# A transformer block on one core: GpSimd, not ScalarE, rounds the modulated LayerNorm rows to half precision

**Profile.** One profiled execution on the slowest core, in us unless ns is written; L12 is line 12 of the kernel. 1 busy time (PEld: TensorE's weight loads), 2 busy tenths in 40 slices (PEclk: granted clock), 3 DMA queues, 4 the chain that ended last, 5 costly groups with the idle time before them and its releaser, 6 DMA issues.

```text
span 922.2 us, 12755 instructions
## 1 busy us (share of the span) xinstructions
PE 869.9 (94%) x4178; PEld 414.4 (45%) x4178; DVE 479.6 (52%) x489; ACT 466.5 (51%) x544; POOL 222.4 (24%) x166
## 2 busy tenths in 40 slices
PE   1984889999999999999999999999999999999998
PEld 1831444444444445544444444544444444444443
DVE  4968655898788700058888617885122212122112
ACT  7969766788888811138888611323321311320320
POOL 2443240222222200022222321233321321320330
PEclk9987899999999999999999999999999999999999
DMA  8955102205222100012221221232001001002001
GB/s 299 340 91 146 57 1 69 56 14 139 68 68 69 34 1 0 0 36 80 81 74 40 78 117 68 70 100 103 0 23 46 0 12 57 0 0 68 0 0 45
DMA packets 19612, 58.83 MB, mean 64 GB/s; under 512 B 3824, under 2 KB 5744, under 8 KB 17920
## 3 DMA queue, kind: packets, MB, share of 16 engines
q1 hardware_dynamic: 19584, 58.46, 20.3%
HBM read 53.52 MB, written 4.93 MB: 63 GB/s over the span
## 4 chain that ended last, share of the span: by engine, by line
PE 52%; issue 9%; DVE 2%; POOL 0%; ACT 0%; DVEq 0%; POOLq 0%; ACTq 0%
PE bank L1120 20%; PE lora_bank L1137 10%; PE bank L933 7%; PE bank L935 7%; PE bank L934 7%; DVE lora_bank L668 1%; PE bank L1067 1%; DVE weights_region L672 1%; POOL constants_region L363 0%; PE lora_bank L980 0%; ACT down_weights_region L459 0%; DVE dequant_region L658 0%; DVE scratch_region L821 0%; PE lora_bank L982 0%; POOL x_region L376 0%
## 5 line engine op out<-in xcount | busy, mean ns | idle before, releaser
L381 POOL TENSOR_TENSOR hidden_region<-scratch_region,hidden_region 128x512 f32 x112 | 147.7, 1319 | 514.9 <-ACT hidden_region L482 514.9
L821 DVE SCALAR_TENSOR_TENSOR scratch_region<-bank,scratch_region 128x512 f32<-128x512 f32 x112 | 77.3, 690 | 289.7 <-PE bank L1120 146.1
L1120 PE MATMUL bank<-x_region,dequant_region 128*128 (+1 forms) x896 | 194.2, 379 | 0.6 <-DVE scratch_region L821 0.6
L933 PE MATMUL bank<-x_region,weights_region 128*128 128x512 f16 x448 | 169.9, 379 | 7.1 <-DVE weights_region L672 7.1
L934 PE MATMUL bank<-x_region,weights_region 128*128 128x512 f16 x448 | 169.8, 379 | 0.0
L935 PE MATMUL bank<-x_region,weights_region 128*128 128x512 f16 x448 | 169.8, 379 | 0.0
L482 ACT ACTIVATE hidden_region<-scratch_region 128x512 f32 (+1 forms) x112 | 70.7, 631 | 164.1 <-DVE scratch_region L821 163.9
L628 DVE SCALAR_TENSOR_TENSOR dequant_region<-dequant_region 128x1536 f32<-128x1536 f32 x70 | 143.9, 2055 | 2.4 <-ACT dequant_region L437 0.7
L1120 PEld LDWEIGHTS bank<-x_region,dequant_region 128*128 x896 | 87.6, 98 | 106.3 <-issue 1.0
L437 ACT ACTIVATE dequant_region<-dequant_region 128x1536 f32<-128x1536 f32 (+1 forms) x68 | 105.6, 1558 | 0.0
L437 ACT ACTIVATE dequant_region<-z_region 128x1536 f32<-128x1536 int32 (+1 forms) x61 | 96.6, 1590 | 10.4 <-DVE x_region L628 5.1
(11 more groups left out here) (113 smaller groups left out, 843.9 us busy)
## 6 DMA issues: line engine op xcount, KB each, us to landing
dequant_region<-in_scales_m SPq DMA_DIRECT2D x28, 384.0 KB, 5.3
z_region<-in_codes_m SPq DMA_DIRECT2D x9, 768.0 KB, 6.7
z_region<-in_codes_a SPq DMA_DIRECT2D x4, 1024.0 KB, 7.7
z_region<-in_x SPq DMA_DIRECT2D x8, 512.0 KB, 4.1
weights_region<-in_x SPq DMA_DIRECT2D x8, 512.0 KB, 3.3
weights_region<-gates SPq DMA_DIRECT2D x16, 256.0 KB, 3.6
out<-weights_region SPq DMA_DIRECT2D x16, 256.0 KB, 2.0
down_weights_region<-in_codes_m SPq DMA_DIRECT2D x5, 768.0 KB, 6.5
```

The costliest lines, as they stand in the source:

```text
L381: pool.tensor_tensor(dst[:, 1], hidden_row[:, s], dst[:, 0], ALU.subtract).then_inc(hid_lo, 1)
L821: dve.scalar_tensor_tensor(hidden_row[:, s], up_bank[s], scale, hidden_row[:, s], ALU.mult, ALU.mult)\
L933: pe.matmul(dst, lhs[0], rhs[0], start=first, stop=False)
L1120: last = pe.matmul(bk.rearrange("p (t n) -> p t n", t=4), F_gu[:, 2 * i + s, g, k * P:(k + 1) * P], h2T[:, bass.ds(4 * tg, 4), a, k], star ...
```

**Old kernel.**

| what | value |
|---|---|
| time, median of 3 runs | 922.35 us (922.34 to 923.96) |
| the profiled execution's own time | 924.01 us |
| its span in the trace | 922.2 us |
| TensorE (PE) busy | 869.9 us, 94% |
| VectorE (DVE) busy | 479.6 us, 52% |
| ScalarE (ACT) busy | 466.5 us, 51% |
| GpSimd (POOL) busy | 222.4 us, 24% |
| rounding on ScalarE (L472), 16 times | 1.056 to 1.058 us each |
| subtraction on GpSimd (L376), 16 times | 2.121 to 2.946 us each |

**Task.**

```python
mod = (silu(c) @ wmod).reshape(8, 6, 1, 512)           # sa, ca, ga, sb, cb, gb
h = layernorm(x) * (1 + ca) + sa                       # first LayerNorm, x is 8 x 256 x 512
q, k, v = lin_lora(h, dequant(codes_attn[i]), ...)     # i = 0, 1, 2; 4-bit codes with scales
x1 = h + lin_lora((q + k + v) / 3, dequant(codes_attn[3]), ...)
d = lin_lora(silu(lin_lora(x1, gate)) * lin_lora(x1, up), down)   # 512 -> 1792 -> 512
x = x + ga * (x1 + d)
h = layernorm(x) * (1 + cb) + sb                       # second LayerNorm
x = x + gb * ((silu(h @ W_gate.T) * (h @ W_up.T)) @ W_down.T)
```

**Modification.** The rounding copy of `hmod` leaves ScalarE's `ln_modulate` and becomes a `tensor_copy` on GpSimd, just ahead of the subtraction that was there. GpSimd now waits for the modulation itself, and then for its own copy. The wait for the LoRA transfer, whose source lies where the first half-precision rows go, moves from ScalarE to GpSimd.

```diff
-            def ln_low(L, b, dst, hmod):
+            def ln_halves(L, b, dst, hmod):
+                pool.wait_ge(ln_mod, L + 1)
+                view4 = dst[:, bass.ds(2 * b, 2)].rearrange("p j a k n -> p a k j n")
+                pool.tensor_copy(view4[:, 0], hmod.rearrange("p k (j n) -> p k j n", j=2)).then_inc(ln_hi, 1)
                 pool.wait_ge(ln_hi, L + 1)
-                view4 = dst[:, bass.ds(2 * b, 2)].rearrange("p j a k n -> p a k j n")
                 pool.tensor_tensor(view4[:, 1], hmod.rearrange("p k (j n) -> p k j n", j=2), view4[:, 0],
                                    ALU.subtract).then_inc(ln_lo, 1)
...
             ln_first(0)
             ln_first(1)
-            ln_low(0, 0, hT, hmod1)
-            ln_low(1, 1, hT, hmod1)
+            pool.wait_ge(lora_out, 64)
+            ln_halves(0, 0, hT, hmod1)
+            ln_halves(1, 1, hT, hmod1)
...
-            def ln_modulate(L, b, kind, dst, hmod):
+            def ln_modulate(L, b, kind, hmod):
                 act.wait_ge(ln_T, L + 1)
                 wait(act, ln_lo, L)
                 for k in range(KT):
...
                 last.then_inc(ln_mod, 1)
-                act.wait_ge(ln_mod, L + 1)
-                view4 = dst[:, bass.ds(2 * b, 2)].rearrange("p j a k n -> p a k j n")
-                act.activation(view4[:, 0], hmod.rearrange("p k (j n) -> p k j n", j=2), ACT.Copy).then_inc(ln_hi, 1)
...
                     if i == 4 and u > 1:
-                        if u == 2:
-                            act.wait_ge(lora_out, 64)
-                        ln_modulate(u - 2, u - 2, 0, hT, hmod1)
+                        ln_modulate(u - 2, u - 2, 0, hmod1)
```

More of the change, by code:

```diff
@@ L392, in _ @@
             ln_first(1)
-            ln_low(0, 0, hT, hmod1)
-            ln_low(1, 1, hT, hmod1)
+            pool.wait_ge(lora_out, 64)
+            ln_halves(0, 0, hT, hmod1)
+            ln_halves(1, 1, hT, hmod1)
             ln_first(2)
             for b in range(2, 5):
-                ln_low(b, b, hT, hmod1)
+                ln_halves(b, b, hT, hmod1)
             ln_first(3)
             for b in range(5, NB):
-                ln_low(b, b, hT, hmod1)
+                ln_halves(b, b, hT, hmod1)
             with pool.Fori(0, HALF) as m:
@@ L408, in _ @@
                 ln_power(4 + b, 2)
-                ln_low(NB + b - 1, b - 1, h2T, hmod2)
+                ln_halves(NB + b - 1, b - 1, h2T, hmod2)
             def group(tg):
@@ L416, in _ @@
             group(0)
-            ln_low(2 * NB - 1, NB - 1, h2T, hmod2)
+            ln_halves(2 * NB - 1, NB - 1, h2T, hmod2)
             with pool.Fori(1, TG) as tg:
@@ L495, in _ @@
                     if i == 4 and u > 1:
-                        if u == 2:
-                            act.wait_ge(lora_out, 64)
-                        ln_modulate(u - 2, u - 2, 0, hT, hmod1)
+                        ln_modulate(u - 2, u - 2, 0, hmod1)
                     if i == 6:
                         attn_high(u - 1)
-            ln_modulate(2, 2, 0, hT, hmod1)
+            ln_modulate(2, 2, 0, hmod1)
             for i in range(3):
@@ L509, in _ @@
                 act.activation(M1T[:, ht, 0], fold_bank[ht], ACT.Copy, scale=MS / (3.0 * WS * WS)).then_inc(m_hi, 1)
-            ln_modulate(3, 3, 0, hT, hmod1)
+            ln_modulate(3, 3, 0, hmod1)
             def x1_high(tg, k):
@@ L520, in _ @@
             x1_high(0, 1)
-            ln_modulate(4, 4, 0, hT, hmod1)
+            ln_modulate(4, 4, 0, hmod1)
             x1_high(0, 2)
@@ L525, in _ @@
             x1_high(1, 0)
-            ln_modulate(5, 5, 0, hT, hmod1)
+            ln_modulate(5, 5, 0, hmod1)
             x1_high(1, 1)
@@ L531, in _ @@
             x1_high(1, 3)
-            ln_modulate(6, 6, 0, hT, hmod1)
+            ln_modulate(6, 6, 0, hmod1)
             x1_high(2, 0)
             x1_high(2, 1)
-            ln_modulate(7, 7, 0, hT, hmod1)
+            ln_modulate(7, 7, 0, hmod1)
             x1_high(2, 2)
@@ L601, in _ @@
             with act.Fori(1, NB) as b:
-                ln_modulate(NB + b - 1, b - 1, 8, h2T, hmod2)
+                ln_modulate(NB + b - 1, b - 1, 8, hmod2)
             def group(tg):
@@ L613, in _ @@
             group(0)
-            ln_modulate(2 * NB - 1, NB - 1, 8, h2T, hmod2)
+            ln_modulate(2 * NB - 1, NB - 1, 8, hmod2)
             with act.Fori(1, TG) as tg:
```

**Predicted.** TensorE was taken to bound the kernel from the first product to the end; 1.0 us gained in decoding less 0.5 us lost at the last token group made 922.35 about 921.9 us, range 920.4 to 923.7 us.

**After the run.** New time over old: 1.0047, so close to no change.

| | before | after |
|---|---|---|
| time, median | 923.30 us (922.34 to 924.16, 5 runs) | 927.51 us (926.87 to 928.09, 5 runs) |
| ratio to before | | 1.0047 (95% interval 1.0032 to 1.0062) |
| the profiled execution's own time | 924.01 us | 926.87 us |
| its span in the trace | 922.2 us | 925.1 us |
| VectorE busy | 479.6 us | 484.2 us |

The kernel became slower by 0.47%, some 4.3 us.

What follows compares the result with a forecast made beforehand.

Steps and rivals of the forecast that it cites:

- The step that failed: Second LayerNorm: TensorE never waits for the rows, ScalarE and GpSimd have room, so moving eight roundings is worth nothing.
- The gain at the decoding stretch: Decoding stretch before the first product: without ScalarE's rounding, squares, VectorE's product and TensorE's third fold move up about 1.0 us.
- The loss at the last token group: Start of last token group: GpSimd's rounding takes 1.5 us against ScalarE's 1.06 us, so TensorE starts about 0.5 us later.
- The strongest way to the other side: Copy slowed beside VectorE delays statistics and last group about 2 us, no fold gain: about 924.4 us; slower by over 0.2%: 0.2.

**Why the prediction was wrong.**

**Main cause.** In the second LayerNorm GpSimd makes the copy and the subtraction one behind the other, just when VectorE normalises the next batch row. VectorE's two normalising instructions take 0.54 us each when GpSimd is idle; under the subtraction alone they took 2.73 us a row, under copy and subtraction 3.48 us. VectorE had no 0.75 us to spare: a row had taken 9.94 us, at TensorE's pace, with some 0.25 us in which VectorE waited for TensorE, and now took 10.33 us at VectorE's. TensorE, which has two PSUM banks to run ahead in, met the delay at the end of the stage, as a wait of 3.03 us instead of 0.56 us, and then ran at a mean clock of 0.72 between 634 and 640 us where it had had the full 2.4 GHz. The late rows make 3.18 us and the clock 1.69 us, together 4.87 us in the two traces, against 2.00 us that the kernel after was ahead when the stage began. With the second LayerNorm's rounding put back on ScalarE alone the kernel took 922.20 us against 923.52 us of the kernel before, with the first one's put back alone 927.76 us. And with all of the change kept, but GpSimd's copy moved ahead of the small power that VectorE's normalising waits for, it took 922.33 us: the same copy on the same engine without the loss (0.38 us of it is left in that stage of its trace).

**Where the prediction failed.** It said that in the second LayerNorm "TensorE shows no wait for the rows at all, and ScalarE and GpSimd both have room beside the down projection, so the eight roundings moved there should be worth nothing". The step that failed is this term put at nothing: it measured 4.87 us. Both halves of its reason were nearly true of the trace (TensorE waited there once, 0.56 us, for a VectorE product that stands behind the last normalising), and the conclusion was not. It asked whether the two engines that trade the work had room, and not who works beside the engine that gets more. VectorE was 85% busy in that stage (60.42 of 71.34 us), and its 2.73 us for two instructions that take 1.00 us together when GpSimd is idle (the first row of the stage shows it) was there to be read.

The Trainium skill, "SBUF — State Buffer", section "Who interferes with whom", says that VectorE and GpSimd share a pair of ports as an exclusive lock, that a `tensor_scalar` in a two-port mode or, against a GpSimd instruction that reads SBUF, an instruction with two SBUF inputs needs it, and that the later one is held until the other is done. This case agrees, as far as its rows go (none shows the mode that an instruction ran in): the normalising tile took 0.54 us alone and 2.39 us under the subtraction, and the gate's multiplication went from 0.69 to 1.83 us when it stood there instead.

**The gain at the decoding stretch**, forecast as about 1.0 us by the rounding gone from ScalarE: the mechanism held and the size was too small. Counted from the start of the second fold, the VectorE product that the third fold waits for started 1.1 us earlier, which is the forecast gain. It also took 2.29 us instead of 2.73 us: it now started 0.17 us ahead of GpSimd's normalising instead of 0.93 us behind it, which the prediction didn't see. So the third fold came 1.53 us earlier, and in every run with this part of the change it came 19.52 or 19.53 us behind the second, in the two without it 21.03 and 21.05 us. The stretch up to the first product became 2.04 us shorter (35.32 to 33.28 us); the last 0.5 us is a higher clock of TensorE in the third fold (0.69 against 0.50 from 93 to 99 us), whose cause no run separates.

**The loss at the last token group**, forecast as 0.5 us by a copy of 1.5 us: mis-sized, with nothing lost. The copy took 1.04 us, as long as ScalarE's 1.06 us, and the wait stayed at 0.64 us.

**The strongest way to the other side** named contention with VectorE, but as a delay of GpSimd in the first LayerNorm that ends at about 924.4 us. The contention came in the second LayerNorm, with VectorE the one that is held. The range of 920.4 to 923.7 us missed the 927.51 us by nearly 4 us, and that one step, worth 4.87 us in the traces, is more than the miss. The two smaller errors, a larger gain at the fold and no loss at the last group, pointed the other way.

**What to carry to other kernels.**

Before work moves to GpSimd, look at what VectorE does in the same microseconds, not only at whether GpSimd has room: two instructions of VectorE that show 2.73 us here and 1.00 us where GpSimd is idle were the sign that one more GpSimd instruction would be paid for by VectorE. GpSimd's program order is then worth as much as the choice of engine: the same copy, 1.04 us long, cost VectorE 0.75 us a row behind the power that releases it, and 0.33 us ahead of it, which was still within the time that VectorE had spare. A small overrun of a side engine also grows where the engine it delays has run ahead: 0.4 us a row became one wait of 3 us, and that wait cost another 1.7 us of clock.

**What the runs showed of the hardware.**

- In the second LayerNorm VectorE got one of the instructions that were held in between two of GpSimd's. With copy and subtraction back to back its two tiles took about 1.2 and 2.4 us; with two copies and the subtraction 1.16 and 1.25 us, and the third held instruction 1.83 us. A second copy of 1.04 us therefore did not make the row longer (10.34 us with either).
- The holding goes both ways. In the decoding stretch of the kernel before, GpSimd's four normalising instructions started at 89.00 us and took 5.05 us in all; VectorE's product of 89.93 us took 2.73 us, and the next two, most of their time beside GpSimd's subtraction of 94.69 us (2.95 us), took 4.41 us. In the kernel after, VectorE's product started first (89.16 against 89.33 us): the products took 2.29 and 2.48 us, and GpSimd's four instructions 10.11 us. So the delay moved from the engine that TensorE waits for to the one that it doesn't.
- TensorE's clock after a wait isn't told by the length of the wait alone. Behind 3.03 us of idleness the clock of 634 to 640 us was 0.72, behind 2.60 us at the same place 1.00. In the first product the kernel before and the one with only the first rounding put back both waited 2.60 us (until 135.16 and 136.46 us), and from 134 to 141 us the clock was 0.76 in one and 1.00 in the other: 1.7 us of difference that the change didn't make.
- A float32 to half-precision copy of 128x1024 took GpSimd 1.04 us and ScalarE 1.06 us; GpSimd's subtraction with two operands took 2.13 us.
